# A cross-network recommendation tower: doubling matrix and dense context operands padded with zeros to 128 rows

### What is the reference?

```python
e = jnp.stack([tbl_f[ids[:, f]] for f in range(39)], axis=1)      # 2048 samples, 39 fields, 16 wide
x0 = xk = e
for idx, (W, b) in enumerate(params):                            # three layers, W: 39 x k x 128
    z = jnp.einsum('bhd,bkd,hks->bsd', x0, xk, W) + b[None, :, None]
    z = jax.nn.relu(z)
    if idx != n_layers - 1:
        xk = z[:, :64, :]
        direct.append(z[:, 64:, :])
    else:
        direct.append(z)
logit = jnp.sum(jnp.concatenate(direct, axis=1), axis=-1)        # 2048 x 256
h = jnp.concatenate([logit, dense_ctx], axis=1)                  # + 16 context columns = 272
h = jnp.maximum(h @ W_top1 + b_top1, 0.0)                        # 272 x 512
h = jnp.maximum(h @ W_top2 + b_top2, 0.0)                        # 512 x 256
y = h @ W_top3                                                   # 256 x 1
```

### What was edited?

The doubling matrix and `xk_once` become tiles of their own with 128 rows; the 64 upper rows of the matrix and of `xk_once` are zeros. The context weights and values also get 128 rows, of which 16 hold data and the others zeros. GpSimd writes the zeros once at the start, and the loads of the dense weights and of the context, and TensorE, wait for that. The scratch for the descriptors of GpSimd's gathers is 4096 bytes a partition instead of the default 16384.

```diff
-        two_halves = sb("two_halves", [P, COLS + P])
-        xk_once, twice = two_halves[HALF:P, 0:COLS], two_halves[HALF:P, COLS:]
-        wt1_ctx, context_now = two_halves[0:CONTEXT, 0:HID1], two_halves[0:CONTEXT, COLS:]
+        xk_once = sb("xk_once", [P, COLS])
+        twice = sb("twice", [P, P])
+        wt1_ctx = sb("wt1_ctx", [P, HID1])
+        context_now = sb("context_now", [P, P])
...
@@ sync
-                        sp.dma_start(context_now, t["context_t"][i, :, :]).then_inc(context_loaded, 16)
+                        else:
+                            sp.wait_ge(zeroed, 1)
+                        sp.dma_start(context_now[0:CONTEXT, :], t["context_t"][i, :, :]).then_inc(context_loaded, 16)
@@ gpsimd
+            nc.gpsimd.memset(xk_once[0:HALF, :], 0.0)
+            nc.gpsimd.memset(wt1_ctx[:, :], 0.0)
+            nc.gpsimd.memset(context_now[:, :], 0.0).then_inc(zeroed, 1)
+
             pool.wait_ge(ids_loaded, 16)
@@ scalar
+            act.wait_ge(zeroed, 1)
...
-            act.dma_start(wt1_ctx, t["W_top1"][2 * P:, :]).then_inc(mlp_w_loaded, 16)
+            act.dma_start(wt1_ctx[0:CONTEXT, :], t["W_top1"][2 * P:, :]).then_inc(mlp_w_loaded, 16)
...
-                nc.scalar.activation(xk_once, z_of(q)[0:HALF, :], ACT.Relu,
+                nc.scalar.activation(xk_once[HALF:P, :], z_of(q)[0:HALF, :], ACT.Relu,
@@ tensor
-                nc.tensor.matmul(xk[layer][:, :], twice, xk_once, start=True, stop=True).then_inc(xk_ready[layer], 1)
+                nc.tensor.matmul(xk[layer][:, :], twice[:, :], xk_once[:, :], start=True, stop=True)\
+                    .then_inc(xk_ready[layer], 1)
...
-                         (wt1_ctx, context_now)]
+                         (wt1_ctx[:, :], context_now[:, :])]
...
+            pe.wait_ge(zeroed, 1)
             contract(None, START[0], 0, 1)
@@ kernel
-    nc = bacc.Bacc("TRN2", target_bir_lowering=False, num_devices=1)
+    nc = bacc.Bacc("TRN2", target_bir_lowering=False, num_devices=1, dynamic_dma_scratch_size=4096)
...
-    give("twice", np.repeat(np.eye(HALF, dtype=np.float32), 2, axis=1))
+    give("twice", np.repeat(np.eye(P, HALF, -HALF, dtype=np.float32), 2, axis=1))
```

More of the change, by code:

```diff
@@ L302, in build @@
         gathered = [sem("gathered_early"), sem("gathered_late"), sem("gathered_last")]
+        zeroed = sem("zeroed")
         turned = sem("turned")
@@ L334, in _ @@
             sp.dma_start(ident[:], t["ident"]).then_inc(ident_loaded, 16)
-            sp.dma_start(twice, t["twice"]).then_inc(twice_loaded, 16)
+            sp.dma_start(twice[:], t["twice"]).then_inc(twice_loaded, 16)
             def store_x0t(i, pairs_used=None):
```

### Where does the old version spend its time?

How to read it: one execution, slowest core, us unless ns; L and a number is a source line. 1 busy time by engine, 2 the same in 40 slices (tenths; PEclk the granted TensorE clock), 3 DMA queues, 4 the chain that set the end, 5 groups by cost and what they waited for, 6 DMA issues and landing times. The chain is left out here.

```text
span 2678.6 us, 32475 instructions
## 1 busy us (share of the span) xinstructions
PE 2550.2 (95%) x8896; PEld 1594.6 (60%) x8896; DVE 2248.3 (84%) x2042; ACT 1289.1 (48%) x1504; POOL 2131.1 (80%) x1300
## 2 busy tenths in 40 slices
PE   0699999999999999999999999999999999999998
PEld 0365666656566565666656566666666656566665
DVE  1589889888888989889898888979889798888985
ACT  1255445545545545445445445545445455445543
POOL 6698787887888888788888888888788888876654
PEclk9999999999999999999999999999999999999998
DMA  4757656566556657656566656657656666656641
GB/s 86 196 163 214 186 152 206 144 192 209 157 182 206 165 163 215 176 160 206 148 192 206 170 172 203 183 150 209 194 149 199 166 186 194 194 158 192 208 133 56
DMA packets 122511, 471.41 MB, mean 176 GB/s; under 512 B 26091, under 2 KB 57966, under 8 KB 82227
## 3 DMA queue, kind: packets, MB, share of 16 engines
q1 hardware_dynamic: 93456, 461.31, 57.0%
q0 software_dynamic: 19968, 5.15, 2.1%
q10 hardware_dynamic: 9059, 4.60, 0.7%
HBM read 463.30 MB, written 7.61 MB: 176 GB/s over the span
## 5 line engine op out<-in xcount | busy, mean ns | idle before, releaser
L432 POOL TENSOR_TENSOR product_lo<-products,product_hi 128x1024 fp32r<-128x1024 f32 (+1 forms) x640 | 1524.1, 2396 | 376.6 <-ACT product_hi L559 371.6
L713 DVE TENSOR_TENSOR products<-xk,x_bcast 128x1024 f32<-128x1024 f32 x1024 | 1210.3, 1214 | 326.5 <-PE xk L818 239.9
L559 ACT CAST product_hi<-products 128x1024 fp32r<-128x1024 f32 (+1 forms) x640 | 669.9, 1049 | 969.4 <-DVE products L713 909.7
L838 PE MATMUL z_bank<-products,w_whole 128*128 128x512 f32 (+2 forms) x2176 | 1015.9, 594 | 2.8 <-DVE products L713 2.8
L846 PE MATMUL z_bank<-product_hi,w_hi 128*128 128x512 f32 (+1 forms) x1920 | 952.5, 496 | 22.8 <-ACT product_hi L559 22.6
L424 POOL DMA_INDIRECT gathered_x<-in_tbl,ids_now x624 | 602.2, 965 | 141.2 <-issue 124.9
L848 PE MATMUL z_bank<-product_hi,w_lo 128*128 128x512 f32 (+1 forms) x1792 | 705.6, 394 | 0.0
L852 PE MATMUL z_bank<-product_lo,w_hi 128*128 128x512 f32 (+1 forms) x1920 | 606.3, 397 | 30.3 <-POOL product_lo L432 30.0
L838 PEld LDWEIGHTS z_bank<-products,w_whole 128*128 128x128 f32 (+2 forms) x2176 | 408.3, 189 | 335.0 <-issue 284.7
L846 PEld LDWEIGHTS z_bank<-product_hi,w_hi 128*128 128x128 f32 (+1 forms) x1920 | 362.0, 189 | 289.5 <-issue 180.5
L852 PEld LDWEIGHTS z_bank<-product_lo,w_hi 128*128 128x128 f32 (+1 forms) x1920 | 354.1, 188 | 143.5 <-POOL product_lo L432 61.9
(11 more groups left out here) (31 smaller groups left out, 569.0 us busy)
## 6 DMA issues: line engine op xcount, KB each, us to landing
x_bcast<-x0t_scratch SPq DMA_DIRECT2D x256, 1024.0 KB, 11.4
x_pair<-x0t_scratch SPq DMA_DIRECT2D x128, 546.0 KB
x_bcast<-x0t_scratch SPq DMA_DIRECT2D x64, 768.0 KB, 9.5
x_pair<-x0t_scratch SPq DMA_DIRECT2D x64, 468.0 KB
x_bcast<-x0t_scratch SPq DMA_DIRECT2D x64, 256.0 KB, 9.7
x_stack<-x0t_scratch SPq DMA_DIRECT2D x192, 78.0 KB
gathered_x<-in_tbl,ids_now POOLq DMA_INDIRECT x624, 5.1
x0t_scratch<-x0t SPq DMA_DIRECT2D x16, 256.0 KB
```

Source lines behind the costliest of these rows:

```text
L432: nc.gpsimd.tensor_tensor(product_lo[0:r, at, 0:group.n, :], product_of(i, group, group.c, group.n), product_hi[0:r, at, 0:group.n, :].bit ...
L559: nc.scalar.copy(product_hi[0:r, at, 0:group.n, :], product_of(i, group, group.c, group.n))\
L713: last = nc.vector.tensor_tensor(product_of(i, group, c, n), a.unsqueeze(1).broadcast_to([r, n, COLS]), b, ALU.mult)
L838: last = nc.tensor.matmul(z_now, w_whole[0:r, place[which, c], :], product_of(i, group, c, 1)[:, 0, :], start=(c == 0), stop=(ends and c = ...
```

### What were the times without the change?

| | |
|---|---|
| time before, median of 3 runs | 2678.47 us (2676.16 to 2678.89) |
| profiled execution | 2680.71 us, span 2678.6 us |
| PE (TensorE matmul) busy | 2550.2 us, 95% |
| DVE (VectorE) busy | 2248.3 us, 84% |
| POOL (GpSimd) busy | 2131.1 us, 80% |
| ACT (ScalarE) busy | 1289.1 us, 48% |
| doubling matmul, L818 | 256 instructions, mean 641 ns |
| granted TensorE clock, whole span | 0.996 |
| idle time of TensorE ended by the low parts of GpSimd, L852 | 30.0 us, 47 times |
| first matmul, waits for the first gathers | 55.9 us |

### Faster or slower?

Run time went down by 1.8%.

The changed kernel takes 2628.15 us (median; 2626.74 to 2631.62) against 2677.31 us before: ratio 0.982, 95% interval 0.9803 to 0.9837, so 49.2 us less. The padding rows are rows 0 to 63 for the doubling and rows 16 to 127 for the context.

The account below looks back on a forecast made before the run. TensorE was taken to bound the kernel. Savings of 49 us at the doublings and 26 us in the dense layer, at most 75 us, less 8 us for new waits, gave 2611 us, range 2598 to 2640.

Parts of the forecast that it names:

- TensorE bounds the steady state: Steady state, 1000 to 1160 us: TensorE busy 158.3 of 160 us, VectorE 139.7, GpSimd 132.7.
- the added rows cost it nothing: TensorE's loop: no instruction added or removed; products over 64 and 16 rows only become products over 128.
- The surplus at each doubling: Around the 64-row doubling matmul: 1.93 us taken where 1.55 are needed, surplus 0.38 us, 49 us over 128 doublings.
- The surplus of the dense layer: Four 128-row and two 16-row instructions: 1.06 us where 0.65 would do; 0.41 us saved 64 times, 26 us.
- it comes from the number of rows: On TensorE: the surplus looks like the array emptying whenever the number of active rows changes.
- the zero fills and the scratch add nothing: Zero fills run while GpSimd waits for the ids; the gather scratch still holds many gathers; neither adds time.
- the way in which it might have become slower: Smaller descriptor scratch makes each gather wait for earlier ones, at the start and in the loop; slower had chance 0.03.
- The price set for it: About 2760 us: 2.5 us more on 39 first gathers and on loop gathers, with GpSimd passing 160 us a block.
- new waits take back 8 us: On TensorE: 8 us taken off the at most 75 us gain, for new waits on low parts.
- GpSimd nearing its limit: GpSimd keeps its work while TensorE's block shortens by some 4.7 us: near 145 of the 155 us left.
- the 0.3 us between gathers: GpSimd also has about 0.3 us between gathers, 39 a block, counted into its load.

### Why was the prediction right, and where it was off?

The main cause, outright: a float32 product (two instructions) over 64 or 16 rows between matmuls over 117 or 128 rows costs TensorE a surplus of about 0.4 us, and TensorE sets the kernel's pace. In the trace, padding 124 doublings and the context products of 15 dense layers with zeros took 74.6 us of surplus away; the kernel became 49.2 us faster (2677.31 to 2628.15 us), because some of it came back as waits. The surplus is counted from the distances between the starts of TensorE's instructions, less what the instructions need where nothing disturbs them.

- **That TensorE bounds the steady state, and that the added rows cost it nothing: right.** It was busy 158.3 of 160 us. The 128-row doubling matmul takes 592 ns, the 64-row one took 641 ns.
- **The surplus at each doubling, put at 0.38 us or 49 us in all: right.** The distance over a doubling fell from 1.93 to 1.54 us. Counted over the run, 50.8 us went to 2.4.
- **The surplus of the dense layer, put at 26 us: right.** A part fell from 1.06 to 0.67 us. With the context alone padded the kernel took 2650.39 us, 27.0 us less than before.
- **That it comes from the number of rows: right for 64 and 16 rows, too wide as it was said.** The prediction had the surplus at every change of the number of active rows; 117 and 78 rows in the zeroth layer cost nothing (six instructions in 2.58 us, 0.43 each). With the new tiles, zero fills, waits and small scratch in place but nothing padded, the time was 2678.01 us, ratio 1.0002 (0.9993 to 1.0012). Nor does the place of the rows make it: the doubling read rows 64 to 127, the context rows 0 to 15, and both paid. With the doubling padded and the context not, half of the dense layer's surplus lies on the 128-row instructions (four take 0.64 instead of 0.45 us, the two 16-row ones 0.42 instead of 0.22), so it goes with the change of height. The Trainium skill, "TensorEngine Tiling (Array Packing)", section Tiling Modes, says that changing the tiling mode drains TensorE, and lists 128 rows as no row tiling, 64 and 32 as row tilings. If a matmul over 64 or 16 rows runs in such a row tiling, the trace agrees: these cost 0.4 us each time, 117 and 78 rows nothing. That the mode changes and the array really empties is not seen in the records, only the price.
- **That the zero fills and the scratch add nothing: right,** by the same run. So the way in which it might have become slower, gathers that queue up in a smaller scratch, did not happen: the median time from issue to landing of a gather was 5.3 us after, 5.1 before. The price set for it, 2760 us, does not come out of its terms either: 2.5 us for each of the 39 first gathers make 98 us, which on top of 2611 is about 2709, and 2.5 us for every gather of the loop would bring GpSimd to some 242 us a block. No run shows the 2.5 us.
- **That new waits take back 8 us: this step was off.** In the count of the starts about 20 us came back (the profiled executions are 53.7 us apart), and the medians, 49.2 us apart, miss 25 us of the 74.6. The time, 2628 us, stayed within the range of 2598 to 2640 but 17 us above the forecast. The reason given, GpSimd nearing its limit (145 of 155 us a block), was wrong as well; the 0.3 us between gathers in it were 0.24 (124.9 us at 525 places before). The waits are indeed for GpSimd's low parts, but GpSimd itself had stood idle 3.9 us before one of them. The chain goes back over ScalarE and VectorE to a broadcast piece (a part of the fields' rows, loaded for VectorE's products) that SyncE issues late, after a store and the pair loads (1.01 us of the 1.5 us a block), and to the logit sum of VectorE (0.48 us).
- **What shows it:** with broadcast loads of half the bytes and a quarter of the logit sum in both kernels, the padding was worth 60.5 us (2643.60 to 2583.09); with loads of an eighth of the bytes, and the late piece issued earlier, 74.6 us (2628.29 to 2553.74), nearly the whole surplus: 4.59 us a block of 4.63. (That the medians give the same 74.6 as the count is chance; the profiled executions are 71.9 us apart.) TensorE's waits for low parts of GpSimd then were 3.0 us instead of 42.3, while GpSimd was busy 139.7 of 160 us, more than the 135.7 in the kernel after. So GpSimd was not at its limit. How much the bytes of the loads and how much their order count is not separated. Issuing the piece earlier at full size brought nothing (2633.57 us): VectorE's wait moved to the next piece and grew from 42.8 to 60.8 us.
- **Which part gave back:** only the doubling. With it alone padded the kernel took 2654.42 us, 22.9 us less instead of 49, with the same stalls as the whole change (2.14 us a block behind the piece, 1.26 behind the logit sum); with the context alone padded these stalls stayed as they had been (1.08 and 0.65, against 1.13 and 0.78 before). A reading of it that is only argued: doublings lie between the point where VectorE starts the chain (it multiplies by what a doubling made) and the point where TensorE waits for the chain's end. The chain's length is set by the load or by VectorE, so time that TensorE saves inside that stretch comes back as a wait. The dense layer lies outside both stretches.

### What carries over to other kernels?

Where a matmul over 64 or 16 rows (the two heights measured here) stands alone in a stream of full-height ones, look at the distance between starts around it; if it holds more than the instructions need, padding the operands with zeros to 128 rows cost TensorE nothing here and won the surplus, 0.4 us each time. Before a saving on the bounding engine is summed up, mark the places where that engine already waits, follow each wait back to its first cause, and discount what is saved between that cause and the wait. An engine named as the releaser may itself have been idle: ask what released it.

### What did the runs show that was not expected?

- A saving of 26 us on TensorE in the dense layer arrived whole (27.0 us), and one of 49 us at the doublings by half (22.9 us), in the same kernel and on the same engine. The intervals of the two times overlap; the stalls in the traces tell them apart.
- Of the changes of height, that to 117 and 78 rows in the zeroth layer costs nothing, that to 64 or 16 rows and back 0.4 us. It was 0.39 us at the doubling (64 rows, 512 columns) and 0.39 in the dense layer (16 rows, 128 columns); rows and columns differ together there, so what either does alone is not shown.
- Moving one of several large loads forward by some 2 us did not shorten the wait, it moved it to the next load. The kernel took 2633.57 us, the one it was made from 2628.15; they were timed in different sets, and the intervals of their ratios overlap (0.9815 to 0.9848 and 0.9803 to 0.9837), so that it became slower is not shown.
